# Expert weights transposed before the experts instead of during them, in a fused cross-attention and mixture-of-experts block

**Profiler page.** How to read it: one execution, slowest core, us unless ns; L and a number is a source line. 1 busy time by engine, 2 the same in 40 slices (tenths; PEclk the granted TensorE clock), 3 DMA queues, 4 the chain that set the end, 5 groups by cost and what they waited for, 6 DMA issues and landing times.

```text
span 458.0 us, 9048 instructions
## 1 busy us (share of the span) xinstructions
PE 380.0 (83%) x2769; PEld 350.8 (77%) x2769; DVE 284.4 (62%) x786; ACT 293.8 (64%) x961; POOL 226.9 (50%) x289
## 2 busy tenths in 40 slices
PE   3699889989999999999999897740899999999600
PEld 3598778978988989889889786630899999999500
DVE  2516666668778778777677667551467766676405
ACT  3268778778778877787787766320676666676313
POOL 4513624525664754845742634453235576565632
PEclk9889999999999999999999999885799999999955
DMA  6991000000111001000000000332632233410045
GB/s 187 224 249 44 24 0 2 24 13 1 37 36 32 17 23 34 17 29 0 23 25 3 25 22 1 102 106 71 171 105 78 68 111 115 118 56 20 22 131 158
DMA packets 44114, 28.92 MB, mean 63 GB/s; under 512 B 2957, under 2 KB 41115, under 8 KB 44080
## 3 DMA queue, kind: packets, MB, share of 16 engines
q1 hardware_dynamic: 41472, 24.30, 20.3%
q0 software_dynamic: 2304, 4.20, 2.8%
q10 hardware_dynamic: 304, 0.01, 0.0%
HBM read 17.46 MB, written 11.57 MB: 63 GB/s over the span
## 4 chain that ended last, share of the span: by engine, by line
DVE 26%; ACT 25%; issue 19%; PE 12%; POOL 8%; DMA 7%; SPq 1%; DVEq 0%; POOLq 0%; ACTq 0%
ACT probs L667 17%; DVE neg_max L1139 9%; DVE px L1093 7%; ACT px L680 6%; DVE probs_t L1093 5%; POOL y_tokens L576 4%; DMA y_tokens<-ye,row_i 4%; PE pxb L782 2%; PE q L782 2%; POOL hid L571 2%; DMA y_pick<-y_tokens 1%; DMA wkv_sb<-in_L_xattn_Wkv_dram 1%; PE yb L782 1%; DVE XT L1105 1%; PE sc L782 1%
## 5 line engine op out<-in xcount | busy, mean ns | idle before, releaser
L667 ACT ACTIVATE probs<-sc,neg_max 128x128 f32<-128x128 f32 x256 | 90.7, 367 | 59.2 <-DVE neg_max L1139 59.2
L494 POOL TENSOR_TENSOR probs<-probs,rsums 128x512 f32<-128x512 f32 x64 | 66.6, 1041 | 66.7 <-DVE rsums L1144 66.4
L863 PE MATMUL sc<-XT,q 128*128 128x128 f32 x512 | 67.6, 275 | 0.0
L782 PE MATMUL pxb<-probs_t,X 128*128 128x512 f32 x192 | 58.3, 412 | 7.6 <-DVE probs_t L1093 7.2
L863 PEld LDWEIGHTS sc<-XT,q 128*128 128x128 f32 x512 | 62.2, 192 | 0.7
L782 PE MATMUL q<-lat_t,A 128*128 128x256 f32 x360 | 58.3, 299 | 4.2 <-DVE lat_t L1093 3.6
L782 PE MATMUL yb<-px,Bw 128*128 128x256 f32 x384 | 55.0, 284 | 2.4 <-DVE px L1093 2.3
L1093 DVE TENSOR_TENSOR px<-pxb,px 128x512 fp32r<-128x512 f32 x64 | 44.2, 691 | 20.2 <-ACT px L680 20.0
L667 ACT ACTIVATION_READ_ACCUMULATOR probs<-sc,neg_max 128x1 f32 x256 | 52.0, 203 | 0.0
L782 PEld LDWEIGHTS q<-lat_t,A 128*128 128x128 f32 x360 | 47.6, 194 | 5.6 <-issue 3.0
L782 PEld LDWEIGHTS yb<-px,Bw 128*128 128x128 f32 x384 | 48.5, 189 | 4.3 <-DVE px L1093 4.2
(11 more groups left out here) (185 smaller groups left out, 759.4 us busy)
## 6 DMA issues: line engine op xcount, KB each, us to landing
x_slots<-empty SPq DMA_DIRECT2D x1, 2580.0 KB, 20.2
xe<-x_slots SPq DMA_DIRECT2D x8, 322.5 KB, 3.2
y_tokens<-empty SPq DMA_DIRECT2D x1, 2048.0 KB, 24.9
ew<-in_L_ffn_wi_gate_dram SPq DMA_DIRECT2D x8, 256.0 KB, 3.5
ew<-in_L_ffn_wi_up_dram SPq DMA_DIRECT2D x8, 256.0 KB, 3.9
ew<-in_L_ffn_wo_dram SPq DMA_DIRECT2D x8, 256.0 KB, 4.3
y_pick<-y_tokens SPq DMA_DIRECT2D x8, 256.0 KB, 4.9
tok<-in_ctx_dram SPq DMA_DIRECT2D x8, 128.0 KB
```

The source lines that it names most:

```text
L494: pool.tensor_tensor(probs[:, i % 2], probs[:, i % 2], rsums[:, i % 2].unsqueeze(2).broadcast_to((P, PAIRS, P)), ALU.mult).then_inc(norm_d ...
L667: act.activation(probs[:, r, j], sc_bank[r][:, j * P:(j + 1) * P], ACT.Exp, bias=neg_max[:, r, j:j + 1], accum_out=sums[:, r, j:j + 1]).th ...
L782: mm = pe.matmul(o, w(a), v(b), start=start and t == 0, stop=stop and t == 2, **kw)
L863: mm = pe.matmul(s[:, j], flat(q[:, p, b, h:h + 2]), XT[:, p, b], start=False, stop=j == PAIRS - 1, skip_group_check=True)
```

**Old kernel.**

- time, median of 3: 460.71 us
- profiled execution's own time: 459.8 us
- its span: 458.0 us
- TensorE busy: 380.0 us (83%)
- ScalarE busy: 293.8 us (64%)
- VectorE busy: 284.4 us (62%)
- GpSimd busy: 226.9 us (50%)
- mean granted clock of TensorE: 0.942

**Task.**

```python
# x: 32 x 64 x 128, ctx: 32 x 64 x 128, float32; 16 heads of 64; 8 experts, F = 512, top 2
x = x + tanh(g_xattn) * xattn(ctx, layernorm(x), mask)     # Wq, Wkv, Wout, two layer norms

def moe_forward(x):                                        # x: 2048 tokens x 128
    capacity = int(N / E * 1.25)                           # 320
    probs = softmax(x @ gate_w.T)
    top_k_probs, top_k_idx = top_k(probs, 2)
    top_k_probs /= sum(top_k_probs)
    for k in range(2):
        eid, ew = top_k_idx[:, k], top_k_probs[:, k]
        pos = place of the token among those with the same eid, in order
        valid = pos < capacity
        disp[eid, pos] = x                                 # 8 x 320 x 128
        gate = silu(einsum('ecd,efd->ecf', disp, wi_gate)) # wi_gate: 8 x 512 x 128
        up = einsum('ecd,efd->ecf', disp, wi_up)           # wi_up:   8 x 512 x 128
        y = einsum('ecf,edf->ecd', gate * up, wo)          # wo:      8 x 128 x 512
        out += where(valid, ew * y[eid, pos], 0)
    return out

out = x + tanh(g_ffn) * moe_forward(layernorm(x))
```

**Patch.** The weights of all eight experts are loaded, transposed and split before expert 0. Raw weights of experts 0 to 4 are loaded during the attention into a buffer of their own behind `q`, the others at its end. The turned weights (`ewt`, now one for each expert) lie where attention buffers are dead. The 24 rounds of weights (four transposes on TensorE into one of four banks, a rounding on ScalarE, a subtraction on VectorE) are spread between the steps of the last two groups' routing; 14 of them stand after the last group's `positions`. Between the units only the two turns of rows are left, after units 3 and 6. The loop over the middle experts is written out, and ScalarE runs one small Silu ahead of the experts.

```diff
+EARLY = 5
+W_ORDER = (0, 1, 2, 3, 5, 6, 4, 7)
+W_TURNS = tuple((e, j) for e in W_ORDER for j in range(3))
...
-        def experts(eng, body):
-
-            body(0, 0, 1)
-            body(1, 1, 2)
-            with eng.Fori(1, E // 2 - 1) as it:
-                body(it * 2, 0, it + 1)
-                body(it * 2 + 1, 1, it + 2)
-            body(E - 2, 0, E // 2)
-            body(E - 1, 1, None)
...
-        TURNS = 5
-        TURN_AFTER = {0: 0, 2: 1, 3: 2, 5: 3, 6: 4}
-        TURN_BANK = (tr_bank, r_bank, tr_bank, tr_bank, r_bank)
+        def experts(body):
+
+            for e in range(E):
+                body(e, e % 2, (e + 1) // 2 + 1 if e < E - 1 else None)
...
+        TURNS = 2
+        TURN_AFTER = {3: 0, 6: 1}
+        TURN_BANK = (tr_bank, r_bank)
+        W_BANK = (sc_bank[0], q_bank[0], sc_bank[1], q_bank[1])
...
+            def load_weights(e):
+                for j, w in enumerate((wi_gate, wi_up)):
+                    sp.dma_start(raw_weights(e)[:, j], w[e:e + 1].rearrange("o (c p) d -> p (o c) d", p=P)
+                                 ).then_inc(in_ew[e], 16)
+                sp.dma_start(raw_weights(e)[:, 2], wo[e:e + 1].rearrange("o d (c f) -> d (o c) f", c=FC)
+                             ).then_inc(in_ew[e], 16)
...
+                if n - 2 < EARLY:
+                    load_weights(n - 2)
...
+            sp.wait_ge(s_done, (NG - 1) * HALVES)
+            for e in range(EARLY, E - 1):
+                load_weights(e)
+            store_x1(NG - 2, 0)
             sp.wait_ge(s_done, LAST)
-            load_expert(0, 0)
-            load_expert(1, 1)
-            store_x1(NG - 2, 0)
+            load_weights(E - 1)
             store_x1(NG - 1, 1)
...
+            def weights_round(t):
+                act.wait_ge(w_turned, t + 1)
+                e, j = W_TURNS[t]
+                act.copy(flat(ewt[e][:, j, 0]), W_BANK[t % 4][:]).then_inc(w_hi, 1)
...
             px_round(LAST - 2, 1, HALVES - 2)
             probs_round(LAST - 1, 1, False)
+            weights_round(0)
             copy_xnt(NG - 2)
             px_round(LAST - 1, 1, HALVES - 1)
+            weights_round(1)
             gate_ratio(NG - 2)
             copy_y(NG - 1)
+            for t in range(2, 7):
+                weights_round(t)
+            copy_xnt(NG - 1)
+            weights_round(7)
+            weights_round(8)
+            gate_ratio(NG - 1)
+            act.activation(silu_warm[:], tanhs[:, 0:1], ACT.Silu)
+            for t in range(9, 3 * E):
+                weights_round(t)
             turn_round(0, 0, 0)
             turn_round(0, 0, 1)
...
+            def turn_weights(t):
+                e, j = W_TURNS[t]
+                if t >= 4:
+                    pe.wait_ge(w_lo, t - 3)
+                if j == 0:
+                    pe.wait_ge(in_ew[e], 48)
+                for c in range(FC):
+                    mm = pe.transpose(W_BANK[t % 4][:, c * P:(c + 1) * P], raw_weights(e)[:, j, c], ident[:])
+                mm.then_inc(w_turned, 1)
...
             transpose_xn(NG - 2, 0)
+            turn_weights(0)
             out_heads(NG - 1, 1, 0, 4)
             mix(LAST - 1, NG - 1, 1, HALVES - 1, False)
             out_heads(NG - 1, 1, 4, HEADS // 2)
+            turn_weights(1)
+            turn_weights(2)
             route_logits(NG - 2)
             out_heads(NG - 1, 1, HEADS // 2, 3 * HEADS // 4)
             positions(NG - 2)
             out_heads(NG - 1, 1, 3 * HEADS // 4, HEADS)
-            turn(0, 0, 0, 1)
+            turn_weights(3)
+            turn_weights(4)
             pe.wait_ge(slot_done, NG - 1)
             transpose_y(NG - 1)
-            turn(0, 0, 1, 1)
+            for t in range(5, 8):
+                turn_weights(t)
             transpose_xn(NG - 1, 1)
             route_logits(NG - 1)
-            turn(0, 0, 2, 1)
+            turn_weights(8)
+            turn_weights(9)
             positions(NG - 1)
+            for t in range(10, 3 * E):
+                turn_weights(t)
             pe.wait_ge(slot_done, NG)
-            turn(0, 0, 3, 1)
-            turn(0, 0, 4, 1)
+            turn(0, 0, 0, 1)
+            turn(0, 0, 1, 1)
...
                 for u in range(UNITS):
+                    if first and u == 0:
+                        pe.wait_ge(w_lo, 3 * E)
...
             px_rest(LAST - 2, 1, HALVES - 2)
             probs_rest(LAST - 1, 1)
+            weights_rest(0)
             px_rest(LAST - 1, 1, HALVES - 1)
             route(NG - 2)
             place(NG - 2, 0)
+            weights_rest(1)
             residual(NG - 1, 1, NG // 2 - 1)
-            turn_rest(0, 0, 0)
+            for t in range(2, 5):
+                weights_rest(t)
             token_norm(NG - 1, 1)
-            turn_rest(0, 0, 1)
+            weights_rest(5)
+            weights_rest(6)
             route(NG - 1)
             place(NG - 1, 1)
-            turn_rest(0, 0, 2)
-            turn_rest(0, 0, 3)
-            turn_rest(0, 0, 4)
+            for t in range(7, 3 * E):
+                weights_rest(t)
+            turn_rest(0, 0, 0)
+            turn_rest(0, 0, 1)
```

More of the change, by code:

```diff
@@ L93, in flamingo_block @@
         tanhs = sb("tanhs", [P, 2])
[L95 to L101, removed]
+        silu_warm = sb("silu_warm", [P, 1])
         stats = sb("stats", [P, GB, 6])
@@ L111, in flamingo_block @@
         rsums = sb("rsums", [P, 2, PAIRS])
-        probs = sb("probs", [P, 2, PAIRS, P])
-        probs_t = sb("probs_t", [P, 2, 2, 512], F32R)
         yt = sb("yt", [P, TC, P])
@@ L142, in flamingo_block @@
         row_i = sb("row_i", [P, 2, SC], U32)
+        with ExitStack() as second:
+            A = sb("A", [P, 2, HEADS, D], F32R, second)
+            Bw = sb("Bw", [P, 2, HEADS, D], F32R, second)
+            X = sb("X", [P, 2, 2, GB, D], F32R, second)
+            probs_t = sb("probs_t", [P, 2, 2, 512], F32R, second)
+            XT = sb("XT", [P, 2, GB, P], F32, second)
+            lat_t = sb("lat_t", [P, 2, 2, GB, S], F32R, second)
+            probs = sb("probs", [P, 2, PAIRS, P], F32, second)
+            tok = sb("tok", [P, 2, GB, D], F32, second)
+            attention = (A, Bw, X, probs_t, XT, lat_t, probs, tok)
+            px = sb("px", [P, 2, 2, GB, HEADS, S], F32R, second)
+            q = sb("q", [P, 2, GB, HEADS, S], F32, second)
+            ew_early = sb("ew_early", [P, EARLY, 3, FC, P], F32, second)
+        attention_bytes = bytes_of(attention)
         with ExitStack() as first:
+            sb("attention_before_px", [P, attention_bytes], U8, first)
             sb("px_of_parity_0", [P, 2, GB, HEADS, S], F32R, first)
@@ L151, in flamingo_block, with turned_weights @@
             w_t = sb("w_t", [P, 3 * HEADS // 2, P], F32, first)
-        with ExitStack() as second:
-            px = sb("px", [P, 2, 2, GB, HEADS, S], F32R, second)
-            q = sb("q", [P, 2, GB, HEADS, S], F32, second)
         with ExitStack() as third:
-            hid = sb("hid", [P, TOP_K, 2, FC, CAP], F32R, third)
+            def turned_weights(e):
+                return sb(f"ewt{e}", [P, 3, 2, FC, P], F32R, third)
+            ewt = [None] * E
+            ewt[0] = turned_weights(0)
@@ new lines, in flamingo_block @@
+            sb("rest_of_A", [P, bytes_of((A,)) - bytes_of((ewt[0],))], U8, third)
+            ewt[4] = turned_weights(4)
+            sb("rest_of_Bw", [P, bytes_of((Bw,)) - bytes_of((ewt[4],))], U8, third)
+            ewt[5], ewt[6] = turned_weights(5), turned_weights(6)
+            assert bytes_of((ewt[5], ewt[6])) == bytes_of((X, probs_t, XT, lat_t))
+            sb("probs_and_tok", [P, bytes_of((probs, tok))], U8, third)
+            ewt[1], ewt[2] = turned_weights(1), turned_weights(2)
+            x1_all = sb("x1_all", [P, NT, D], F32, third)
@@ new lines, in flamingo_block @@
+            assert bytes_of((ewt[1], ewt[2], x1_all)) == bytes_of((px,)) // 2
+            ewt[7] = turned_weights(7)
+            hid = sb("hid", [P, TOP_K, 2, FC, CAP], F32R, third)
+            assert bytes_of((ewt[7], hid)) == bytes_of((px,)) // 2
+            ew_late = sb("ew_late", [P, E - EARLY, 3, FC, P], F32, third)
+            ewt[3] = turned_weights(3)
+            sb("rest_of_q", [P, bytes_of((q,)) - bytes_of((ew_late, ewt[3]))], U8, third)
+            xe_t = sb("xe_t", [P, 2, 2, SC * P], F32R, third)
@@ L157, in flamingo_block @@
+            ye = sb("ye", [P, 2, SC, D], F32, third)
+            yet = sb("yet", [P, ROWS], F32, third)
+            silu = sb("silu", [P, 2, CAP], F32, third)
             hid_full = sb("hid_full", [P, 4, CAP], F32, third)
[L158 to L161, removed]
+            sb("rest_of_ew_early", [P, bytes_of((ew_early,)) - bytes_of((xe_t, ye, yet, silu, hid_full))], U8, third)
@@ L162, in flamingo_block @@
             xe = sb("xe", [P, 2, SC, ROW], F32, third)
[L164 to L169, removed]
         with ExitStack() as fourth:
@@ L212, in flamingo_block @@
         scattered, xn_free = [sem("scattered0"), sem("scattered1")], sem("xn_free")
```

(64 more changed lines are left out.)

**Estimate beforehand.** TensorE, full in the experts, was taken as the bound: 9.2 us of turns removed, less 2.6 us lost to GpSimd, leaves about 6.6 us, with the transition near even; 454.0 us predicted, range 450.0 to 458.5 us.

**Effect.** New time over old: 0.9836, so faster.

The kernel with the change takes 453.01 us (median of 4 runs, 452.73 to 454.01) against 460.73 us before (4 runs, 460.07 to 461.46): ratio 0.9836, interval 0.9818 to 0.9854, which is 7.7 us less. The profiled execution took 453.14 us, with a span of 451.2 us, against 458.0 us before.

The account below looks back on a forecast made before the run.

Parts of the forecast that it names:

- a third of the work removed from a middle expert is lost to GpSimd: Middle experts: one of three turns, 0.44 us, lost to a longer wait for GpSimd's subtraction; 2.6 us in six experts.
- the third place: Middle experts: the turn ahead of GpSimd's first subtraction also lets GpSimd begin earlier, so its 0.44 us is not lost.
- The forecast for expert 0: Expert 0: all three weight turns taken out count, at 0.44 us each; the loss to GpSimd was counted only in six experts.
- The transition: Between attention and experts: last scatter 1 to 2 us later, 1 to 1.5 us back from the clock, near even.
- the later start: Last two groups' routing: seven subtractions, with their transposes on TensorE, push the last scatter back by 1 to 2 us.
- the gain from the clock: Start of the experts: TensorE no longer stands still, so the first products run faster, 1 to 1.5 us back.
- the rounds of weights fill the wait for the scattered rows: Transition: seventeen of 24 new subtractions, 11.7 us, just fill VectorE's 11.89 us wait for the rows of expert 0.
- 6.6 us for the experts: Experts: 21 turns removed from seven experts, 9.2 us, less 2.6 us lost to waiting for GpSimd.
- The way to the other side: Transition: TensorE at low clock through 17 rounds, experts some 7 us later, routing 2 us later, 463 us; slower given 0.05.

**Why the prediction was right, and where its terms were off.**

The time fell from 460.73 to 453.01 us; 454.0 us was forecast, with a range of 450.0 to 458.5 us.

**The main cause is that TensorE has 84 transposes less to do in the experts, where it was full.** From 360 to 370 us it was busy for 10.00 of 10 us at the full clock before. The weight turns taken out of there shorten a middle expert from 13.58 us (81.46 / 6) to 12.68 us (76.09 / 6), 5.4 us in six of them. With the transposes alone put back between the units, with no work on ScalarE or VectorE behind them, no weights loaded during the experts and the loop written out, a middle expert took 13.56 us and the kernel 459.08 us. So neither the load taken off ScalarE, VectorE and the DMA queues nor the loop written out had a share that can be seen; the loop had none by the trace of before either, where the written-out expert 1 took 13.58 us and those inside the loop 13.57 us.

**The forecast that a third of the work removed from a middle expert is lost to GpSimd held, to the size.** A middle expert lost 12 transposes, 3 x 0.44 = 1.32 us of TensorE's time, and got 0.90 us shorter; 0.44 us of loss was forecast, 0.42 us was measured. The step was that one of three turns (a turn is one round of four transposes) only covered a wait: the down product waits for GpSimd, which makes two sends of 128 rows of the expert before (0.97 to 0.99 us each) between its first and its second subtraction. The wait grew from 0.32 to 0.75 us. One round of four transposes put back ahead of this wait (behind unit 2) brought it back to 0.33 us and left the expert at 12.69 us; the same round behind it (unit 5) left the wait at 0.77 us and made the expert 13.12 us. The forecast's claim on the third place, that the round ahead of GpSimd's first subtraction costs its full time, is shown by difference only: all three cost 0.88 us, which leaves 0.44 us for it.

**The forecast for expert 0 was too large for the transposes.** I had counted all three turns there, 1.32 us. It got 1.52 us shorter, but with the transposes put back it took 11.11 us, 0.90 us more than the 10.21 us without them. The other 0.62 us up to the 11.73 us of before is the clock, a second effect that made up for the first by luck.

**The transition came out near even, as forecast, because the later start and the gain from the clock nearly cancel.** The last group's slot numbers came 2.17 us later after the last row maximum (26.88 against 24.71 us), a little more than the 1 to 2 us forecast for the rounds between the steps of the routing. Only about half of it is these rounds' own time. In the changed kernel TensorE's clock in the stretch from 286 to 293 us was 0.60 against 0.76 before, and the first output products took 2.51 us on the chain where they had taken 1.71 us. Six kernels with the same ten rounds were traced, the changed one among them. In the 7 us that begin 1.9 us after the start of the last row maximum, the clock was 0.76 in three of them, and their slot numbers came after 26.2 to 26.3 us; it was 0.58 to 0.60 in the three others, and theirs came after 26.8 to 26.9 us. With the ten rounds left out, at a clock of 0.76, it was 25.13 us. So at like clock the rounds cost 1.1 us, the lower clock goes with another 0.6 us, and 0.4 us stay open; why the clock is lower in some executions is open too. From the slot numbers to the first product 0.90 us came back, since the transposes of the rows took 0.63 instead of 1.09 us, at the full clock, and since the DMA of the rows started with 0.5 us less behind the slot numbers (7.27 instead of 7.81 us). That the rounds of weights fill the wait for the scattered rows was right: with the last 14 of them left out, the transposes of the rows began 10.50 us after the slot numbers, against 10.51 us with them.

**The clock gave back 1.5 us at the start of the experts in the profiled execution**, 0.84 us up to the first silu and 0.62 us in expert 0, at the upper end of the 1 to 1.5 us. TensorE stood still for 12.34 us there before, at a granted clock of 0.50 (1.2 GHz of 2.4 GHz); now it transposes, at 0.50 up to 314 us and at 1.00 from 316 us on. From the start of the first product to that of the fourth, with one round of transposes between, it took 3.30 us before and 1.84 us in the kernel with the transposes put back: the difference is these 1.5 us. The Trainium skill has this as a rule (TensorE: Matmul & The Clock Gate, section "What's actually happening"): the low clock is the state of rest, and activity releases it. The trace agrees, 0.50 with nothing to do and 1.00 after the first rounds.

But the filled hole doesn't secure the full clock. Five kernels with all 24 rounds were traced, the changed one among them, and they are the same up to the first product. In three the first product took 0.68 us, in two it took 1.14 us, as in the kernel without the 14 rounds. Ahead of the transposes of the rows TensorE had waited 1.10, 0.93 and 0.69 us in the three and 0.62 and 1.80 us in the two, so the length of this wait alone doesn't tell which comes. What decides it isn't shown, and in part this term is luck. With the 14 rounds left out the clock was 0.50 up to 330 us and the kernel took 455.93 us with less work.

In sum: 5.4 us in the middle experts, 0.9 us of transposes in expert 0 and 1.5 us of clock are 7.8 us; the later start, 2.17 - 0.90, takes 1.3 us. That leaves 6.5 us of the 6.8 us by which the two profiled spans differ; the other 0.3 us lie in the attention and behind the last silu (-0.87 and +0.52 us). The medians differ by 7.7 us, 0.9 us more; the profiled execution of before took 459.8 us, which is 0.9 us under its median. Executions differ by this much and more: in the six kernels of the experiments the attention alone, the same instructions, ends up to 2.1 us apart. The forecast counted no net time for the transition and 6.6 us for the experts. Measured are 0.2 us gained for the transition, with all of the clock's 1.5 us counted to it, and 5.4 + 0.9 = 6.3 us of transposes in the experts.

The way to the other side, TensorE at the low clock through all the rounds behind the routing, with the experts some 7 us later, was real in part only. The first of these rounds took 0.85 us each from start to start (1.1 us had been put there), the later ones 0.60 us.

**What to carry to other kernels.**

When work is moved off an engine that is full, ask of each piece what the engine does next. Where it waits for another engine, which doesn't itself wait for this piece, moving the piece off only lengthens the wait: one round ahead of such a wait was worth nothing, the same round behind it its full 0.44 us. Work put into a hole costs nothing while the hole's end is set elsewhere, and on TensorE it can pay by keeping the clock up for what follows; here it did so in three traces of five. Sends on GpSimd with computation on the same engine are a chain: sends that were moved behind the computation left waits of up to 2.2 us for their landing ahead of the next computation, and the kernel's last send began 2.3 us later behind the last silu.

**What the runs showed of the hardware.**

With 14 rounds of transposes left out, TensorE waited for 11.81 us at clock 0.50, and its products stayed at the low clock from 324.9 to 330.6 us; up to the end of expert 0 this cost 2.2 us against the kernel with the rounds.

With the rounds in place the clock was 0.50 in the first of them (312 to 314 us, TensorE busy for 2.00 of 2 us) and 1.00 from 316 us on, with nothing but transposes on the engine. It stayed up over the waits that followed in three of five traced kernels, with 1.10, 0.93 and 0.69 us ahead of the transposes of the rows and 1.38 us behind them. In two it was down at the first product (1.14 instead of 0.68 us), with 0.62 and 1.80 us ahead and 1.38 and 1.28 us behind.

In the kernel without the first ten rounds TensorE waited for 2.67 us and, behind one short set of transposes, for 1.39 us, and the next products took 1.14 and 1.00 us instead of 0.68 and 0.60 us. By its trace a start 1.7 us earlier was worth 0.2 us at the end of expert 0.

GpSimd's indirect sends of 128 rows took 0.97 us each and followed each other every 1.28 us, and with all five of an expert sent in a row the wait for their landing ended 1.6 to 2.2 us after the last one's end.
